# The lower bound on the squared head norms: a second reduction against a tensor_scalar

## What was changed

The sum of squares is written directly to `nrm` instead of to column 0 of `sq2`, and the maximum with 1e-24 is a tensor_scalar with a constant on the 8 sums in place, instead of a second reduction over pairs (sum, 1e-24). The tile `sq2` and its one memset are gone.

```diff
@@ -308,7 +308,6 @@
         nrm = sb("nrm", [128, SLOTS, 2, NT, LH])
-        sq2 = sb("sq2", [128, 2, LH, 2])
         tab = sb("tab", [128, DEPTH, 4, NT, LD])
@@ -480,7 +479,6 @@
                 step(nc.vector.tensor_copy(selb[:, :], selt))
-                step(nc.vector.memset(sq2[:, :, :, :], 1e-24))
                 for d in range(DEPTH):
@@ -1638,8 +1636,8 @@
                             n, t = tile_of(i)
                             dve.wait_ge(f_sq, m + 1)
                             a = nrm[:, u, n == "q", t, :]
-                            link(nc.vector.tensor_reduce(sq2[:, m % 2, :, 0], by_head(sqr[m % 2]), axis=AX.X, op=ALU.add))
-                            nc.vector.tensor_reduce(a, sq2[:, m % 2, :, :], axis=AX.X, op=ALU.max).then_inc(f_ss, 1)
+                            link(nc.vector.tensor_reduce(a, by_head(sqr[m % 2]), axis=AX.X, op=ALU.add))
+                            ts(a, a, 1e-24, None, ALU.max).then_inc(f_ss, 1)
```

## The computation

```python
def l2norm(t):
    return t / jnp.clip(jnp.linalg.norm(t, axis=-1, keepdims=True), 1e-12)
...
qkv = h @ wqkv
q, k, v = jnp.split(qkv, 3, axis=-1)
...
q = l2norm(q) * qs
k = l2norm(k) * ksc
q, k = rotary_xpos(q, k)
o = local_attention(q, k, v)
```

## The kernel as it stood

| | |
|---|---|
| median of 3 runs | 3096.82 us (3085.96 to 3100.57) |
| the profiled execution's own time | 3096.82 us |
| its span | 3095.2 us |
| mean granted TensorE clock | 0.859 |
| PE busy | 2451.7 us (79%) |
| VectorE (DVE) busy | 1712.2 us (55%), 3825 instructions |
| ScalarE (ACT) busy | 1703.0 us (55%), 3827 instructions |
| GpSimd (POOL) busy | 540.8 us (17%), 699 instructions |

### Profiler output for the unedited kernel

How to read it: one execution, slowest core, us unless ns; L and a number is a source line. 1 busy time by engine, 2 the same in 40 slices (tenths; PEclk the granted TensorE clock), 3 DMA queues, 4 the chain that set the end, 5 groups by cost and what they waited for, 6 DMA issues and landing times. The chain is left out here.

```text
span 3095.2 us, 40209 instructions
## 1 busy us (share of the span) xinstructions
PE 2451.7 (79%) x13102; PEld 1178.5 (38%) x13102; DVE 1712.2 (55%) x3825; ACT 1703.0 (55%) x3827; POOL 540.8 (17%) x699
## 2 busy tenths in 40 slices
PE   2789777777688977777868887878787888787777
PEld 1226422545323632253522462235452255224444
DVE  2653565655383457556547336564736735647463
ACT  0364366766355436776626543666753743567564
POOL 0112112121021210303002121130301121113110
PEclk9689779998877978999878896989987998779998
DMA  5201210000110121000011021000002012100000
GB/s 197 65 20 46 62 37 6 1 1 4 54 42 21 44 58 42 1 1 1 5 54 43 29 67 49 20 1 1 1 8 76 18 56 64 35 8 1 1 1 31
DMA packets 95302, 98.43 MB, mean 32 GB/s; under 512 B 12864, under 2 KB 79680, under 8 KB 94656
## 3 DMA queue, kind: packets, MB, share of 16 engines
q1 hardware_dynamic: 90992, 87.32, 9.1%
q0 software_dynamic: 4096, 8.40, 0.9%
HBM read 52.03 MB, written 42.86 MB: 31 GB/s over the span
## 5 line engine op out<-in xcount | busy, mean ns | idle before, releaser
L1244 ACT ACTIVATE stage_memory<-banks 128x512 f32<-128x512 f32 x1024 | 542.4, 599 | 338.4 <-PE banks L875 335.3
L1567 DVE TENSOR_REDUCE mx<-banks 128x1 f32<-128x512 f32 x896 | 561.5, 684 | 203.5 <-PE banks L862 201.9
L875 PE MATMUL banks<-stage_memory 51*128 51x512 bf16 x1024 | 362.0, 448 | 61.7 <-ACT stage_memory L1244 47.7
L891 PE MATMUL banks<-stage_memory 128*16 128x512 f32 x2048 | 328.9, 721 | 81.0 <-ACT stage_memory L1260 80.6
L862 PE MATMUL banks<-stage_memory 48*128 48x512 bf16 x896 | 342.3, 467 | 34.4 <-DMA stage_memory<-scr_parts 20.1
L1347 ACT ACTIVATE stage_memory<-banks,lm,nrm 128x192 f32<-128x192 f32 (+1 forms) x512 | 248.9, 513 | 0.2
L1733 POOL TENSOR_TENSOR rs<-ve,mhalf 128x4 f32<-128x4 f32 x49 | 49.7, 1017 | 1027.6 <-DVE ve L1420 1027.6
L1759 POOL TENSOR_TENSOR stage_memory<-stage_memory,tab 128x512 f32<-128x512 f32 x128 | 162.7, 1272 | 345.2 <-ACT stage_memory L1305 321.6
L1601 DVE TENSOR_TENSOR stage_memory<-stage_memory,banks 128x352 f32<-128x352 f32 (+1 forms) x144 | 78.9, 548 | 210.7 <-PE banks L954 76.5
L1677 DVE TENSOR_REDUCE lm<-banks 128x4 f32<-128x768 f32 (+1 forms) x128 | 112.5, 879 | 143.5 <-PE banks L1071 143.4
L862 PEld LDWEIGHTS banks<-stage_memory 48*128 48x128 bf16 x896 | 64.9, 98 | 289.9 <-DVE mx L1567 154.9
(11 more groups left out here) (228 smaller groups left out, 4728.4 us busy)
## 6 DMA issues: line engine op xcount, KB each, us to landing
stage_memory<-scr_parts SPq DMA_DIRECT2D x256, 96.0 KB, 2.6
scr_parts<-stage_memory SPq DMA_DIRECT2D x34, 384.0 KB, 2.7
scr_parts<-stage_memory SPq DMA_DIRECT2D x34, 256.0 KB, 3.0
scr_y<-stage_memory SPq DMA_DIRECT2D x24, 320.0 KB, 2.7
stage_memory<-scr_x SPq DMA_DIRECT2D x24, 256.0 KB, 3.3
mw<-in_moe_w SPq DMA_DIRECT2D x1, 4900.0 KB, 21.4
scr_parts<-stage_memory SPq DMA_DIRECT2D x34, 128.0 KB, 2.8
fw<-in_ffn_w SPq DMA_DIRECT2D x1, 3114.0 KB, 27.8
```

What stands on the lines that cost most here:

```text
L875: mm(bank[(3, 4, 6)[v % 3]][:, :], kst[rows_k, n, pair, t * 128:(t + 1) * 128], qst[rows_k, n, pair, :], start=True, stop=True).then_inc(s ...
L891: r = mm(bank[5][32 * hh:32 * hh + 16, :], vaug[u][:, t, GRP * g + hh, :], pt[(v + k) % PTB], start=(t == 0), stop=(t == NT - 1))
L1244: fn(pt[v % PTB], bank[(3, 4, 6)[v % 3]][:, :], ACT.Exp, scale=float(DH) ** -0.5) \
L1567: nc.vector.tensor_reduce(mx[n % 2][:, c:c + 1], bank[i % 3][:, :], axis=AX.X, op=ALU.max).then_inc(a_mx, 1)
```

## Expected

Where keys are made, GpSimd's L1769 waits for VectorE's reciprocal behind the addition. Some 60 blocked items at 0.23 us make 14 us; two thirds, 9 us, less 1 us of gain, gives 3105 us, range 3090 to 3128.

## Timing with the edit

Run time went up by 0.59%.

| | before | after |
|---|---|---|
| median | 3087.47 us (22 runs) | 3101.56 us (22 runs) |
| lowest to highest | 3068.66 to 3104.30 us | 3088.43 to 3130.22 us |
| ratio to before, 95% interval | 1 | 1.0059 (1.0037 to 1.0081) |
| span of the profiled execution | 3095.2 us | 3114.2 us |
| mean granted TensorE clock | 0.859 | 0.854 |

The kernel became slower. By its interval the ratio stands for 11 to 25 us; the medians lie 14.1 us apart. The time before of 3096.82 us, from which the prediction started, was the median of 3 runs; the median of 22 is 9.4 us lower. The instruction that was L1642 is now L1640, the addition L1650 is L1648, and GpSimd's L1759 and L1769 are L1757 and L1767.

A forecast was written before the change was run, and what follows sets the result against it.

The forecast's parts named there:

- the step on the wait: Query and key preparation: the new tensor_scalar, streaming SBUF to SBUF, waits for GpSimd's operation; 0.23 us per blocked item.
- That the new instruction would wait: Small VectorE instruction beside GpSimd's L1759: expected to wait as the addition of two SBUF inputs does, unlike the old reduction.
- That the addition had mostly paid the wait already: Addition behind the small instruction: already pays most of the wait, its excess 34 us; new is only what follows release.
- warning that ScalarE's root would slip: Slow side: if ScalarE's root and the GpSimd operations slip with the tensor_scalar, 3125 us.
- The price of one blocked item: Each blocked tensor_scalar: 0.09 us from start to start plus 0.14 us the addition was ahead, 0.23 us.
- 60 items at 0.23 us: Some 60 of 128 items blocked, 14 us in all; two thirds taken, 9 us.
- That the granted clock would not change: Whole kernel: the granted clock should not change; no time was counted for it.
- The largest chance, 0.58: Whole time: 0.58 for within, against 0.04 for faster and 0.38 for slower.
- 2.3 us of gain by the bare operation: VectorE, 128 small instructions: 152 ns instead of 170 ns, about 18 ns each, 0.07%, only part on the path.

## Review

### Why the step on the wait was right, and which terms were mis-sized

An item is one projected tile of queries or keys. An item loop is the 16 items of one turn of the batch in one of the two local layers, 8 for each of its two sequences (slots); the kernel has eight such loops. Its length is taken from the first ScalarE copy to the end of the last addition, in one profiled execution.

**The main cause.** In this kernel a tensor_scalar of VectorE that reads and writes SBUF does not run beside GpSimd's cosine multiplication of two SBUF tiles (L1759, L1757 after): it ends 0.02 to 0.04 us after it. The reduction it replaced took 169 to 173 ns inside and outside of such instructions. In 48 of 128 items the new instruction falls there and lasts up to 1268 ns. With only this instruction turned back into a reduction (over one element, without the bound), and all else as in the changed kernel, the ratio to the kernel before was 0.9999 (0.9972 to 1.0027); with only this instruction changed, the item loops took 439.9 us against 427.6 before and 439.0 in the changed kernel. With the GpSimd instruction halved, the wait behind it shrank by the same 0.54 us.

**That the new instruction would wait.** The prediction inferred it from a neighbour: the addition of two SBUF tiles took up to 1703 ns in the kernel before, and in the case it looked at it ended 0.55 us behind a GpSimd instruction, while the reduction in the same place kept its 170 ns. This held. The Trainium skill, "SBUF — State Buffer", section "Who interferes with whom", says that on trn2 a tensor_reduce never contends for the port pair shared with GpSimd, while copy, cast and tensor_scalar can. The traces agree with that rule: 160 to 173 ns in every reduction that stood in this place, up to 1272 ns in the tensor_scalars.

**That the addition had mostly paid the wait already.** Also right, and the reason why 46.9 us of waiting in the long tensor_scalars (the sum of what they take over 0.17 us) add only 12.5 us to VectorE: the addition lost its own 34.5 us of waiting. Here is the steady state, in the second slot. Before:

```profile
1308.88 1.27 POOL L1759 TENSOR_TENSOR stage_memory<-stage_memory,tab 128x512 f32<-128x512 f32 x1
1308.92 0.17 DVE L1642 TENSOR_REDUCE nrm<-sq 128x8 f32<-128x16 f32 x1
1309.01 1.69 DVE L1650 TENSOR_TENSOR stage_memory<-stage_memory 128x512 f32<-128x512 f32 x1
...
1310.95 1.04 POOL L1769 TENSOR_TENSOR stage_memory<-stage_memory,nrm 128x512 f32<-128x512 f32 x1 [0.80 <-DVE nrm L1653]
...
1311.96 1.27 POOL L1759 TENSOR_TENSOR stage_memory<-stage_memory,tab 128x512 f32<-128x512 f32 x1
```

And after:

```profile
1308.66 1.28 POOL L1757 TENSOR_TENSOR stage_memory<-stage_memory,tab 128x512 f32<-128x512 f32 x1
1308.70 1.26 DVE L1640 TENSOR_SCALAR nrm<-nrm 128x8 f32<-128x8 f32 x1
1309.88 0.68 DVE L1648 TENSOR_TENSOR stage_memory<-stage_memory 128x512 f32<-128x512 f32 x1
...
1310.81 1.04 POOL L1767 TENSOR_TENSOR stage_memory<-stage_memory,nrm 128x512 f32<-128x512 f32 x1 [0.88 <-DVE nrm L1651]
...
1311.82 1.27 POOL L1757 TENSOR_TENSOR stage_memory<-stage_memory,tab 128x512 f32<-128x512 f32 x1
```

GpSimd's instruction ends, VectorE is released, finishes the addition and the reciprocal, and GpSimd, idle for 0.80 us before and 0.88 us after, goes on with the keys. The period from one cosine multiplication to the next is 3.08 us before and 3.16 us after. The prediction's warning that ScalarE's root would slip came true without a price at the reciprocal: ScalarE's idle time before the roots, ended by the bound, grew from 18.2 to 35.0 us, but VectorE's reciprocal, which needs the root, still starts right behind the addition (0.1 us of idle time in all 128).

**The price of one blocked item: mis-sized.** The prediction took 0.23 us for each item in which the small instruction would wait: the 0.09 us from one start to the next, and 0.14 us that the addition seemed to be ahead. The two lines of idle time in front of the key multiplication say 0.88 - 0.80 = 0.08 us. The tensor_scalar too has its start behind it when it is released: it ends 0.02 to 0.04 us later, and the addition ends at 1310.56, 0.62 us behind GpSimd's end, against 0.55 us before. With the tensor_scalar kept in all but the four first items the loops lost only 3.2 us, for 40 long ones of 124. The prediction's 60 items at 0.23 us were too large in price, and somewhat in count: 48 tensor_scalars waited, and before them 40 additions.

**The first item: left out of the sum.** The prediction's sum counted new time only where an addition had waited, and had no term for a wait that none had paid. The first item of a loop has no addition behind it, since there is no item before it to finish. Before (VectorE's row at 518.25 is the reduction, and L1633 is the next item's first instruction):

```profile
516.98 2.51 POOL L1759 TENSOR_TENSOR stage_memory<-stage_memory,tab 128x512 f32<-128x512 f32 x2 [23.53 <-ACT stage_memory L1305]
...
518.25 0.17 DVE L1642 TENSOR_REDUCE nrm<-sq 128x8 f32<-128x16 f32 x1
518.34 0.25 DVE L1469 RECIPROCAL st<-banks 128x16 f32<-128x16 f32 x1
518.62 0.29 DVE L1470 TENSOR_TENSOR SQ<-banks,st 128x128 f32<-128x128 f32 x1
...
518.83 0.68 DVE L1633 TENSOR_TENSOR stage_memory<-banks,tab 128x512 f32<-128x512 f32 x1
```

After:

```profile
514.97 2.50 POOL L1757 TENSOR_TENSOR stage_memory<-stage_memory,tab 128x512 f32<-128x512 f32 x2 [23.53 <-ACT stage_memory L1303]
...
516.24 1.25 DVE L1640 TENSOR_SCALAR nrm<-nrm 128x8 f32<-128x8 f32 x1
...
517.41 0.24 DVE L1467 RECIPROCAL st<-banks 128x16 f32<-128x16 f32 x1
517.69 0.29 DVE L1468 TENSOR_TENSOR SQ<-banks,st 128x128 f32<-128x128 f32 x1
517.90 0.68 DVE L1631 TENSOR_TENSOR stage_memory<-banks,tab 128x512 f32<-128x512 f32 x1
```

From the start of GpSimd's pair to the second item's L1633 or L1631 it is 1.85 us before and 2.93 us after: 1.08 us, all from the tensor_scalar. VectorE has no slack here: PE waits for the second of the two short instructions that follow, 0.70 us before (first line) and 1.78 us after:

```profile
519.06 0.63 PE L803 MATMUL banks<-cst,SQ 128*128 128x128 f32 x4 [0.70 <-DVE SQ L1470]
...
518.13 0.63 PE L801 MATMUL banks<-cst,SQ 128*128 128x128 f32 x4 [1.78 <-DVE SQ L1468]
```

The fifth item's copy starts 12.15 us into the loop and not 11.00 us. In four turns the first items' wait is 4.3 us. With the tensor_scalar in these four instructions alone the first layer's loops took 197.6 us against 191.1, which is 2.2 us more than their wait; the next step bears on that. In the second layer the first item's instruction lay outside GpSimd's multiplications and kept its short time.

**That the granted clock would not change: wrong in detail.** Here are the windows of one first-layer loop, before and then after: its first five items, the sixth, the seventh and eighth, and the second slot. Behind the busy times of PE, weight loads, VectorE, ScalarE and GpSimd stands the granted clock:

```profile
516.20:529.40 13.20, 11.07 (x44) 5.71 (x42) 11.12 (x25) 11.65 (x23) 9.14 (x8) 1.00 0.00 0
529.40:534.50 5.10, 2.47 (x12) 1.26 (x11) 3.91 (x10) 2.57 (x6) 3.70 (x4) 1.00 0.02 3
534.50:541.80 7.30, 4.17 (x17) 2.07 (x16) 4.97 (x12) 4.40 (x11) 2.55 (x2) 1.00 0.00 0
541.80:563.80 22.00, 17.29 (x72) 8.79 (x71) 20.36 (x42) 17.81 (x39) 14.19 (x12) 0.92 0.00 1
```

```profile
514.20:528.50 14.30, 10.92 (x43) 5.68 (x42) 12.90 (x24) 11.61 (x22) 9.01 (x8) 1.00 0.00 0
528.50:534.50 6.00, 3.23 (x12) 1.36 (x12) 4.10 (x10) 3.11 (x6) 3.83 (x4) 0.89 0.01 3
534.50:541.90 7.40, 4.98 (x17) 2.87 (x16) 5.17 (x12) 4.12 (x10) 2.55 (x2) 0.86 0.00 0
541.90:564.10 22.20, 15.66 (x71) 8.15 (x70) 21.30 (x42) 17.45 (x39) 14.19 (x12) 1.00 0.00 1
```

Before, the clock stayed at 1.00 (2.4 GHz) through the first slot and fell to its lower level (1.2 GHz) for a part of the second; after, the low stretch came at the end of the first slot, where two projections took 1.73 us instead of 1.03 us. The first slot there had become 1.15 us longer by its fifth item and was 2.1 us longer at its end.

What such a stretch costs in the first slot is seen inside one kernel. Before, three of the four first slots of the first layer ran at 1.00 and took 25.6 us; the fourth ran at 0.94 and took 26.4 us. With the tensor_scalar in all but the four first items it was the same: 25.8 us at 1.00 in three turns, 26.6 us at 0.94 in one. So the cost is 0.8 us. In the changed kernel none of the four ran at 1.00 (0.94, 0.94, 0.98, 0.93).

The waits give 4.3 + 44 x 0.08 = 7.8 us, and the loops grew by 11.4 us. Three more turns at 0.8 us, and 1.4 us by which the fourth turn's loop was longer than the first's (51.3 against 49.9 us), are an estimate of 3.8 us for the clock, which fits the 3.6 us that are left. That the later first item moved the low stretch is likely, since in the kernel with four tensor_scalars the delay of 1.07 us at the fifth item grew to 1.8 us by the end of each first-layer loop. It is not shown: the kernel before has such a turn too, and with reductions in all 128 items two first-layer loops took 48.5 us and two 47.5 us.

**The sum.** The prediction added 8 us, to 3105 us. The medians lie 14.1 us apart (11 to 25 us by the interval) and the loops 11.4 us, so the total was too small, and it came that close because its errors went opposite ways: a price of 0.23 us that was 0.08 us, against 4.3 us for the first items and some 3.6 us with the clock, which were not in it. That 3105 us lies only 3.4 us from the measured 3101.56 us is luck: the time that it was added to, 3096.82 us from 3 runs, was 9.4 us above the median of 22 runs. The largest chance, 0.58, was on a time neither faster nor slower, with 0.38 on slower; the measured ratio of 1.0059 (1.0037 to 1.0081) is a small slowdown. The 2.3 us of gain by the bare operation did not exist: the tensor_scalar took 172 ns where it did not wait, and the reduction over pairs 170 ns. The row it was priced by, a constant tensor_scalar of 152 ns, was of another operand, PSUM, and half as wide.

### What to carry to other kernels

- A small VectorE instruction beside a GpSimd instruction is priced by whether it waits for it, not by its size. Look in the trace for a neighbour of the same kind whose maximum is far above its median, and subtract the ends of the two engines' instructions: a constant small difference is the wait.
- Where a chain of such instructions waits anyway, moving the wait to an earlier one costs only the rest behind the release. Count apart the places where nothing waited before, first items of a loop above all: here 4 of 128 instructions made 4.3 of the 7.8 us that the waits added.
- A lower bound on a few sums can be had without that wait as a reduction over pairs (sum, bound), at 170 ns for eight pairs. A reduction over one element, 161 ns, did not wait either, but it applies no bound.

### What the runs showed of the hardware that was not expected

- A blocked tensor_scalar ends 0.02 to 0.04 us behind GpSimd's instruction, although free it takes 172 ns: nearly all of its duration is behind it when it is released. The addition ends 0.55 us behind the release with 0.69 us when free.
- The tensor_scalar on 8 columns of SBUF takes 172 ns; a reduction over 8 x 1 elements 161 ns; one over 8 x 2 elements 170 ns.
